# The order of ScalarE's work within one chunk of a gather stage

### What is the reference?

```python
h = (x_flat @ W_gat).reshape(M, HEADS, NUM_EXPERTS)
e = leaky_relu(a_src[src] + a_dst[dst], 0.2)
ee = exp(e - segment_max(e, dst)[dst])
alpha = ee / (segment_sum(ee, dst)[dst] + 1e-16)
agg = segment_sum(h[src] * alpha[:, :, None], dst).reshape(M, HEADS * NUM_EXPERTS) + b_gat
scores = _layernorm(agg, ln_gamma, ln_beta).reshape(M, HEADS, NUM_EXPERTS).mean(1)
topk_s, topk_i = top_k(scores, 2); w = softmax(topk_s)
for ei in range(NUM_EXPERTS):
    g = where(topk_i == ei, w, 0.0).sum(-1)
    hh = gelu(x @ W1[ei] + b1[ei])
    out = out + g[..., None] * (hh @ W2[ei] + b2[ei])
```

### What was edited?

Inside the loop over the chunks, ScalarE's four parts are put into another order. Nothing else is touched: the instructions, their semaphores and the other engines' programs are the same.

```diff
             scores(0)
             for k in range(NCH):
+                weights(k)
+                for n in pieces_after(k):
+                    expert(n)
+                lines(k)
                 if k + 1 < NCH:
                     scores(k + 1)
-                weights(k)
-                lines(k)
-                for n in pieces_after(k):
-                    expert(n)
             act.wait_ge(t_arg, 1)
```

### Where does the old version spend its time?

One profiled execution on the slowest core, in us unless ns is written; L12 is line 12 of the kernel. 1 busy time (PEld: TensorE's weight loads), 2 busy tenths in 40 slices (PEclk: granted clock), 3 DMA queues, 4 the chain that ended last, 5 costly groups with the idle time before them and its releaser, 6 DMA issues.

```text
span 3052.8 us, 26594 instructions
## 1 busy us (share of the span) xinstructions
PE 1957.8 (64%) x6744; PEld 1272.2 (42%) x6744; DVE 1470.8 (48%) x3955; ACT 1008.5 (33%) x2402; POOL 2024.2 (66%) x2096
## 2 busy tenths in 40 slices
PE   1753888888877777775466778878877887700000
PEld 0542555555555555555433445444544544400000
DVE  8997666666667777666402222122122212211229
ACT  8862333343343434623312222222223232300100
POOL 0004777777777777777767777777777777777540
PEclk9765999999978888886577999999999999855555
DMA  3023333333334444444311121211212111211326
GB/s 111 1 61 95 103 104 103 104 104 103 104 107 115 117 113 123 120 118 105 76 35 32 33 39 33 35 33 34 40 33 40 34 33 32 43 25 18 97 47 228
DMA packets 185961, 223.68 MB, mean 73 GB/s; under 512 B 66558, under 2 KB 149719, under 8 KB 185682
## 3 DMA queue, kind: packets, MB, share of 16 engines
q0 software_dynamic: 80000, 130.79, 20.0%
q1 hardware_dynamic: 105810, 91.19, 9.6%
HBM read 172.67 MB, written 49.17 MB: 73 GB/s over the span
## 4 chain that ended last, share of the span: by engine, by line
PE 25%; POOL 10%; DVE 7%; issue 4%; ACT 3%; DMA 1%; DVEq 0%; POOLq 0%; ACTq 0%
PE f_y L1706 11%; PE f_h L1693 10%; POOL big L1664 8%; PE f_y L1708 4%; DVE res L1992 2%; POOL big L1670 1%; DVE m_stream L1870 1%; DVE m_stream L1865 1%; ACT m_stream L1747 1%; ACT L1763 0%; ACT pair L1757 0%; DVE lists L1847 0%; ACT big L1763 0%; ACT m_stream L1740 0%; DVE lists L1862 0%
## 5 line engine op out<-in xcount | busy, mean ns | idle before, releaser
L1664 POOL DMA_INDIRECT big<-node_dram,src x1024 | 992.9, 970 | 319.8 <-issue 311.4
L888 POOL DMA_INDIRECT g_rows<-y_dram,lists x880 | 856.3, 973 | 279.1 <-issue 251.1
L901 PE MATMUL g_sum<-g_rows,g_hot 128*128 128x257 f32 x1760 | 534.5, 456 | 249.4 <-DMA g_rows<-y_dram,lists 248.8
L1022 DVE TENSOR_TENSOR big<-big,g_sum 128x257 f32 x880 | 371.5, 422 | 347.2 <-PE g_sum L901 260.4
L1693 PE MATMUL f_h<-pair,big 128*128 128x512 f32 (+1 forms) x832 | 400.4, 637 | 209.2 <-ACT pair L1757 121.9
L901 PEld LDWEIGHTS g_sum<-g_rows,g_hot 128*128 128x128 f32 x1760 | 371.7, 222 | 378.3 <-DMA g_rows<-y_dram,lists 303.2
L1706 PE MATMUL f_y<-big 128*128 128x256 f32 x1568 | 388.4, 389 | 0.7 <-DVE big L1820 0.7
L1820 DVE TENSOR_TENSOR big<-f_y,big 128x256 f32<-128x256 f32 x147 | 62.6, 426 | 630.9 <-PE f_y L1708 527.3
L1693 PEld LDWEIGHTS f_h<-pair,big 128*128 128x128 f32 x832 | 168.2, 215 | 417.4 <-issue 195.2
L1706 PEld LDWEIGHTS f_y<-big 128*128 128x128 f32 x1568 | 286.0, 190 | 104.0 <-issue 71.3
L1763 ACT ACTIVATE big<-f_h,b1c 128x512 f32<-128x512 f32 (+1 forms) x208 | 136.9, 664 | 474.7 <-PE f_h L1693 474.3
(11 more groups left out here) (318 smaller groups left out, 2480.3 us busy)
## 6 DMA issues: line engine op xcount, KB each, us to landing
big<-delta_dram SPq DMA_DIRECT2D x49, 384.0 KB, 4.3
delta_dram<-big SPq DMA_DIRECT2D x36, 512.0 KB, 3.0
big<-node_dram,src POOLq DMA_INDIRECT x1024, 2.4
g_rows<-y_dram,lists POOLq DMA_INDIRECT x880, 2.8
value_dram<-m_stream SPq DMA_DIRECT2D x32, 384.0 KB, 2.3
y_dram<-big SPq DMA_DIRECT2D x6, 1028.0 KB, 6.6
big<-in_x_dram SPq DMA_DIRECT2D x6, 1024.0 KB, 10.1
big<-in_x_dram SPq DMA_DIRECT2D x48, 128.0 KB
```

The lines of the kernel that those rows point to most:

```text
L888: pool.indirect_dma_start(rowsg[:, t % G, :], None, y_dram, bass.IndirectOffsetOnAxis(ap=idx1[:, t:t + 1], axis=0)).then_inc(gath[n % STEP ...
L901: nc.tensor.matmul(p_sum[j][:, 0:YW], hot[:, t % G, :], rowsg[:, t % G, :], start=True, stop=True).then_inc(g_mm, 1)
L1022: dve.tensor_tensor(a, a, p_sum[j][:, 0:YW], ALU.add).then_inc(g_sum, 1)
L1664: pool.indirect_dma_start(rec[:, k % RING, c, :], None, node_dram, bass.IndirectOffsetOnAxis(ap=src2[:, k * KC + c:k * KC + c + 1], axis=0 ...
```

### How long did it take before?

| | |
|---|---|
| time, median of 3 runs | 3055.07 us (3053.84 to 3055.72) |
| the profiled execution's own time | 3054.56 us |
| its span in the profile | 3052.8 us |
| busy: PE, DVE, ACT, POOL | 1957.8, 1470.8, 1008.5, 2024.2 us |
| gathers of this stage (L1664), 1024 of them | 992.9 us busy, 970 ns each |
| first products of the experts (L1693) | 400.4 us busy |
| second products (L1706 and L1708) | 388.4 and 136.1 us busy |

### What happened to the run time?

Faster: a run takes 0.62% less time than it did.

The kernel takes 3035.03 us (median of 4 runs, 3034.57 to 3039.15) where the kernel before takes 3054.9 us (median of 4 runs): a ratio of 0.9938, 95% interval 0.9921 to 0.9955, which is a gain of 14 to 24 us. The profiled execution took 3034.82 us, with a span of 3033.1 us. The medians differ by 19.9 us; 12.3 us had been forecast.

A forecast was written before the change was run, and what follows sets the result against it. The prediction took GpSimd's 1024 gathers, about 41 us per chunk of 32, to bound the stage. It summed 3055.1 - 8.4 (waits) - 3.9 (end) = 3042.8 us and predicted 3043 us, range 3039 to 3048 us.

The forecast's parts named there:

- The waits, 8.4 us: In the chunks with experts: Gelus come 2.5 to 4.9 us earlier per chunk, so GpSimd's 8.4 us of waits on VectorE go.
- most of TensorE's gain: In the chunks with experts: beyond the 8.4 us of waits, TensorE's gain buys nothing, because the gathers bind.
- The end, 3.9 us: In the last chunks: the old chunk finishes during the last gather and the scan follows the scores at once, saving 3.9 us once.
- The later scores: Every other chunk, VectorE waits up to 2.4 us; the opposing case, every chunk, adds 58 us, about 3109 us (slower: 0.04).
- The gathers set the length: ... 973 ns each: In the whole stage: GpSimd's gathers set the length, at 973 ns each plus 0.3 us of issue, about 41 us per chunk.

### Why was the prediction right in its direction and wrong in its size?

The main cause of the measured gain is that GpSimd, whose gathers pace the stage, no longer waits for the experts' chain (8.4 us) and that its gathers are held less by VectorE (9.3 us); the end of the stage adds 4.1 us. In the old order the chain through ScalarE and the experts took about 44.4 us per chunk and the gathers some 41. A chunk's first gather needs the product of the chunk four before it (not three), whose buffer it takes. From that product's end to that gather it was 76.6 us at the fifth chunk and 1.05 us at the 25th, and at the 26th and 27th GpSimd waited. In the new order the chain took 41.0 us per chunk, and this lead never fell below 71 us. So TensorE is gone from the chain that ended last.

- **The waits, 8.4 us.** The prediction said that the Gelus come earlier by 2.5 to 4.9 us per chunk, that GpSimd's lead lasts and exactly its waits go. Right: a chunk with experts became 3.4 us shorter (44.4 to 41.0), and the waits went from 8.4 to 0 us; 0.6 us of them were the two ordinary gaps. With a fifth chunk in the ring and the old order they went as well, and the time fell by 7.3 us. That most of TensorE's gain would buy nothing was right too: in the trace it has no matmul between 2577 and 2664 us, where it was busy for 63.7 of 87 us before, and the whole gain is 19.9 us.
- **The end, 3.9 us.** The prediction said that with the scores last the chunk before the last is finished while the last gather is under way. Right: GpSimd's wait for the last stores fell by 4.1 us, from 17.7 to 13.6 us, for 3.9 forecast. The new order in the last seven chunks alone shortened the kernel by 5.5 us; with the old order there and the new one elsewhere the 17.7 us came back.
- **The later scores.** They were to cost VectorE up to 2.4 us in every other chunk. The trace shows 1.68 us of waiting for them at such a chunk (2082.19 us); it did not reach the end of the stage.
- **The step that failed: "The gathers set the length: ... 973 ns each".** The sum took the gathers' own time for a constant and gave it no term. It fell by 9.3 us, from 992.9 to 983.6 us over 1024 gathers, and with it the sum would have been 3033.5 us, for 3035.0 measured. In these traces a gather that starts while VectorE runs an instruction with two inputs in SBUF is held until that instruction ends. Before, VectorE's product of the gathered rows, one instruction of 1.22 us, held one gather in each chunk of a pair with experts, by 0.86 and 0.35 us; after, only one in two chunks, by 0.73 us. With the new order and the product cut into four short ones, no gather at it was longer than 1.15 us, and the gathers took 977.6 us. That it was these holds that cost time, and not only the waits, is shown by the new order in the chunks with experts alone: 16.8 us less (12 to 22), where the waits account for 8.4.

Why there are fewer holds in the new order is a matter of timing, not of the order itself. The products come at the pace of the experts' chain: two chunks took 88.8 us in the old order and 81.9 us in the new one, and the same 88.8 us with a ring of five and the same 81.9 us with the product cut. A held gather sets the row of gathers anew, since the next one starts 1.05 us behind the product's end. From there it was 41.1 us to the next product in before, or 32.9 gathers of 1.25 us, so that the 33rd started 0.17 us into it and was held; in after it was 36.5 us, or 29.2 gathers, and the product fell 0.23 us behind the start of one. As the chain's pace and this distance repeat, so does the pattern. That another pace would give another number of holds is argued from this; no run varied the pace alone. The prediction's mean of 973 ns for a gather, where the ordinary one takes 945 ns, already held these holds.

One point more: a hold costs time only where GpSimd doesn't wait for others behind it. With the old order and the cut product the gathers were 15.8 us shorter and the kernel 6.1 us slower: the waits grew to 33.6 us, and the cut made the experts' chain itself longer, by the longer product and a lower granted clock. With the old order, the cut product and a ring of five it was 24.8 us faster.

### What carries over to other kernels?

When an engine that issues gathers sets the length of a stage, look at the spread of its instructions' durations and at what the other engines run beside the long ones: a sum that takes the mean duration as fixed leaves a term out that the change can move. If a stage is paced by two chains with a ring between them, first ask whether the lead is used up; until it no longer is, savings on the leading side turn into waits, and here one more chunk of ring with a cut-up instruction was worth as much as the new order (24.8 and 19.9 us, with intervals that overlap). In a loop that runs one step ahead, put the wait for the next step's data behind this step's work, as else the last step pays for both.

### What did the runs show of the hardware?

- An indirect gather of 128 rows takes 0.94 us on GpSimd. One that starts while VectorE runs a long instruction with two SBUF inputs, other than in its last 0.2 us, ends 0.75 us behind it: 1.28 to 1.90 us in before at a product of 1.22 us, 1.93 to 2.13 us at scans of 2.3 us one behind the other. A start 0.05 us ahead of the product costs nothing. Short instructions back to back let it in between: 1.01 us, and never over 1.15 us, beside four products of together 1.40 us.
- One input in PSUM makes the difference: none of 26 gathers that started in the first 0.2 us of such a subtraction of 0.43 us took over 0.95 us, while the two that did so at an addition of the same length with both inputs in SBUF took 1.18 and 1.19 us.
- The experts' first products took from 399.6 to 412.5 us for the same work in these traces. Where the experts' chain paced the stage (old order, ring of four), that went into the time; with a granted clock of 0.89 for 0.91 up to the 801st gather, 8.7 us more up to the 833rd were part of a loss. In the kernels where the gathers set the pace it cost nothing. The granted clock fell to 0.50 once in each chunk of the old order while TensorE was idle, and stayed there for 6.8 or 10.2 us.
